# Attention loop of a graph network: larger lots of stored counts, score products kept in PSUM, one buffer of positions

## The diff under test

Three things are altered in the attention loop, and two places are moved to suit.

- The counts are kept in 32 places instead of 16, and SyncE stores them sixteen at a time instead of eight.
- The product of q and k is written back into the PSUM bank of q and summed from there. The two `prod` buffers go. TensorE may write the bank again once the sum is done, where it was the product before.
- `loc_row` has one buffer instead of two. The load of positions `k` is therefore issued when the one-hot matrix `k - 1` has been made, where it was `k - 2` before. Its place in SyncE's loop stays the same.

`q_n`, used before the loop, and one of the two `hots` buffers used after it lie elsewhere.

```diff
-        snaps = take(16 * P)
+        snaps = take(PLACES * P)                      # PLACES = 32
...
-                loc_row = [here(4 * PAIR).bitcast(BF) for _ in range(2)]
+                loc_row = here(4 * PAIR).bitcast(BF)
...
-                prod = [here(512) for _ in range(2)]
...
                         for t in range(-14, BATCHES + BEHIND + 3):
                             k = (t + 11) // 4
                             if (t + 11) % 4 == 0 and 0 <= k < 2 * GI:
-                                later(sp, hotT_done, k - 1)
-                                sp.dma_start(loc_row[k % 2], ...).then_inc(loc_in[k % 2], 16)
+                                later(sp, hotT_done, k)
+                                sp.dma_start(loc_row, ...).then_inc(loc_in, 16)
                             for n in counted_at(t - 2):
-                                if n % 8 == 7:
+                                if n % 16 == 15:
                                     sp.wait_ge(snapped, n + 1)
                                     for lo, hi in ((0, 112), (112, 125)):
-                                        sp.dma_start(... first_c + n - 7:first_c + n + 1 ...).then_inc(snap_out[n // 8 % 2], 16)
+                                        sp.dma_start(... first_c + n - 15:first_c + n + 1 ...).then_inc(snap_out[n // 16 % 2], 16)
...
                         def snapshot(n):
                             act.wait_ge(mm_c, n + 1)
-                            if n % 8 == 0:
-                                later(act, snap_out[n // 8 % 2], 32 * (n // 16))
-                            nc.scalar.copy(snaps[0:125, n % 16 * P:(n % 16 + 1) * P], bank[7][0:125, 0:P]).then_inc(snapped, 1)
+                            if n % 16 == 0:
+                                later(act, snap_out[n // 16 % 2], 32 * (n // PLACES))
+                            nc.scalar.copy(snaps[0:125, n % PLACES * P:(n % PLACES + 1) * P], bank[7][0:125, 0:P]).then_inc(snapped, 1)
...
                         def ask(b, i, at):
                             if i == 0:
                                 pe.wait_ge(hotT_done, b // 4 + 1)
-                                later(pe, prod_done, b - 1)
+                                later(pe, alpha_done, b - 1)
...
                         def one_hots_T(k):
-                            dve.wait_ge(loc_in[k % 2], 16 * (k // 2 + 1))
+                            dve.wait_ge(loc_in, 16 * (k + 1))
                             later(dve, q_done, 4 * k - 4)
-                            nc.vector.tensor_scalar(hot_T[k % 2], loc_row[k % 2], row_p, ...)
+                            nc.vector.tensor_scalar(hot_T[k % 2], loc_row, row_p, ...)
...
                                 dve.wait_ge(q_done, t + 1)
-                                later(dve, alpha_done, t - 1)
-                                nc.vector.tensor_tensor(prod[t % 2]..., bank[t % 2]..., kv[:, t % SLOTS, :, 0:D], ALU.mult).then_inc(prod_done, 1)
+                                nc.vector.tensor_tensor(bank[t % 2]..., bank[t % 2]..., kv[:, t % SLOTS, :, 0:D], ALU.mult).then_inc(prod_done, 1)
...
-                                nc.vector.tensor_reduce(alpha..., prod[t % 2]..., AX_X, ALU.add).then_inc(alpha_done, 1)
+                                nc.vector.tensor_reduce(alpha..., bank[t % 2]..., AX_X, ALU.add).then_inc(alpha_done, 1)
```

More of the change, by code:

```diff
@@ L56 @@
 BIGW = 43400
+PLACES = 32
 GROUPS = -(-N // 5)
@@ L60 @@
 CH2 = CI // 2
+LAST = (CH2 - 1) % 32
+assert CH2 % 16 == 0
 class Chain:
@@ L583, in build @@
         kv_n3 = kv_n.rearrange("p (t d) -> p t d", d=2 * D)
-        q_n = area(B1 + 16384, NT * D)
+        q_n = area(B1 + 16200, NT * D)
         ends = small[:, 0:2 * GI]
@@ L612, in conv_edges @@
                 slot_in = dma_sems(*[f"slot{k}" for k in range(SLOTS)])
-                loc_in = dma_sems("loc_in0", "loc_in1")
+                loc_in, = dma_sems("loc_in")
                 run_out = dma_sems("item_out0", "item_out1")
@@ L652, in _ @@
                             if (t + 11) % 4 == 0 and 0 <= k < 2 * GI:
-                                later(sp, hotT_done, k - 1)
-                                sp.dma_start(loc_row[k % 2], loc_tab[8 * k:8 * (k + 1), :].rearrange("(o i) e -> o (i e)", o=1).to_broadcast([P, 8 * PAIR])).then_inc(loc_in[k % 2], 16)
+                                later(sp, hotT_done, k)
+                                sp.dma_start(loc_row, loc_tab[8 * k:8 * (k + 1), :].rearrange("(o i) e -> o (i e)", o=1).to_broadcast([P, 8 * PAIR])).then_inc(loc_in, 16)
                             for n in counted_at(t - 2):
-                                if n % 8 == 7:
+                                if n % 16 == 15:
                                     sp.wait_ge(snapped, n + 1)
                                     for lo, hi in ((0, 112), (112, 125)):
-                                        sp.dma_start(snap_flat[lo:hi, first_c + n - 7:first_c + n + 1, :], snaps[lo:hi, (n - 7) % 16 * P:(n % 16 + 1) * P].rearrange("p (j l) -> p j l", l=P)).then_inc(snap_out[n // 8 % 2], 16)
+                                        sp.dma_start(snap_flat[lo:hi, first_c + n - 15:first_c + n + 1, :],
+                                                     snaps[lo:hi, (n - 15) % PLACES * P:(n % PLACES + 1) * P].rearrange("p (j l) -> p j l", l=P)).then_inc(snap_out[n // 16 % 2], 16)
                             j = (t - BEHIND - 2) // 2
@@ L665, in _ @@
                             sp.wait_ge(run_out[h], 16 * IT // 8)
-                            sp.wait_ge(snap_out[h], 32 * CH2 // 16)
+                            sp.wait_ge(snap_out[h], 32 * (CH2 // 16 // 2))
                     @block.scalar
@@ L723, in _ @@
                         if layer > 0:
-                            nc.tensor.matmul(bank[7][:, 0:P], ident[:, :], snaps[:, 15 * P:16 * P], start=True, stop=True, skip_group_check=True)
+                            nc.tensor.matmul(bank[7][:, 0:P], ident[:, :], snaps[:, LAST * P:(LAST + 1) * P], start=True, stop=True, skip_group_check=True)
                         pe.wait_ge(q_in, 32)
@@ L790, in one_hots_T @@
                         def one_hots_T(k):
-                            dve.wait_ge(loc_in[k % 2], 16 * (k // 2 + 1))
+                            dve.wait_ge(loc_in, 16 * (k + 1))
                             later(dve, q_done, 4 * k - 4)
-                            nc.vector.tensor_scalar(hot_T[k % 2], loc_row[k % 2], row_p, None, ALU.is_equal).then_inc(hotT_done, 1)
+                            nc.vector.tensor_scalar(hot_T[k % 2], loc_row, row_p, None, ALU.is_equal).then_inc(hotT_done, 1)
                         def count_hots(m):
@@ L807, in _ @@
                                 dve.wait_ge(q_done, t + 1)
-                                later(dve, alpha_done, t - 1)
-                                nc.vector.tensor_tensor(prod[t % 2].rearrange("p (k c) -> p k c", c=D), bank[t % 2][:, :].rearrange("p (k c) -> p k c", c=D),
+                                nc.vector.tensor_tensor(bank[t % 2][:, :].rearrange("p (k c) -> p k c", c=D), bank[t % 2][:, :].rearrange("p (k c) -> p k c", c=D),
                                                         kv[:, t % SLOTS, :, 0:D], ALU.mult).then_inc(prod_done, 1)
@@ L819, in _ @@
                                 nc.vector.tensor_reduce(alpha[t // 8 % 2].rearrange("p (s i h) -> p i s h", s=2, h=HEADS)[:, t % 8 * 2:t % 8 * 2 + 2, :, :],
-                                                        prod[t % 2].rearrange("p (i s h c) -> p i s h c", i=2, s=2, c=CH), AX_X, ALU.add).then_inc(alpha_done, 1)
+                                                        bank[t % 2][:, :].rearrange("p (i s h c) -> p i s h c", i=2, s=2, c=CH), AX_X, ALU.add).then_inc(alpha_done, 1)
                             if 0 <= b < BATCHES:
@@ L865, in conv_finish @@
                 fac = here(6 * HEADS)
-                hots = [area(B1 + 19700 + k * TB * 6 * P, TB * 6 * P).rearrange("p (c n) -> p c n", n=6 * P) for k in range(2)]
+                hots = [area(at, TB * 6 * P).rearrange("p (c n) -> p c n", n=6 * P) for at in (B0, B1 + 19700)]
                 rounds = [(6 * r, min(6 * r + 6, NT)) for r in range(-(-NT // 6))]
@@ L906, in _ @@
                         if layer == 1:
-                            ins_ = nc.tensor.matmul(bank[3][0:NT, 0:P], hi_pick, snaps[:, 15 * P:16 * P], start=True, stop=True)
+                            ins_ = nc.tensor.matmul(bank[3][0:NT, 0:P], hi_pick, snaps[:, LAST * P:(LAST + 1) * P], start=True, stop=True)
                         ins_.then_inc(from_pe, 1)
```

## What the kernel has to compute

```python
HEADS, CH, SCALE = 8, 16, 1 / sqrt(16)

def transformer_conv(x, src, dst, qw, qb, kw, kb, vw, vb, sw, sb):
    q = (x @ qw + qb).reshape(N, HEADS, CH)
    k = (x @ kw + kb).reshape(N, HEADS, CH)
    v = (x @ vw + vb).reshape(N, HEADS, CH)
    alpha = sum(q[dst] * k[src], axis=-1) * SCALE          # one score for each edge and head
    a = exp(alpha - segment_max(alpha, dst)[dst])
    a = a / segment_sum(a, dst)[dst]
    return segment_sum(v[src] * a[:, :, None], dst).reshape(N, 128) + x @ sw + sb

h = relu(transformer_conv(x, src, dst, ...first weights))
h = transformer_conv(h, src, dst, ...second weights)
x = layernorm(x + h)
x = layernorm(x + mean_over_neighbours(x))
x = layernorm(x + edge_network(x))                         # three rounds
return layernorm(x + graph_attention(x))
```

## Baseline

| what | value |
|---|---|
| median of three runs | 6586.8 us |
| profiled execution, its own time | 6581.3 us |
| span in the profile | 6579.6 us |
| VectorE busy | 4172.7 us, 63% |
| GpSimd busy | 4136.5 us, 63% |
| TensorE busy (matmuls) | 3319.8 us, 50% |
| ScalarE busy | 1503.5 us, 23% |
| gathers of k and v, line 635 | x1664, 1647.0 us busy, 990 ns each, 533.9 us idle before them |
| product of q and k, line 809 | x416, 689 ns each, 414.1 us idle before them, 370.8 of it ended by the gather's DMA |
| sum over channels, line 819 | x416, 679 ns each |

### Profiler output for the unedited kernel

The page is one execution under the profiler, slowest core; times in us unless marked ns, Lnnn a source line. Parts: engine busy times, 40 slices in busy tenths (PEclk is TensorE's granted clock), DMA queues, the critical chain, the costliest instruction groups (busy, mean ns, idle before and its releaser), DMA issues. The chain is left out here.

```text
span 6579.6 us, 52760 instructions
## 1 busy us (share of the span) xinstructions
PE 3319.8 (50%) x13794; PEld 2030.1 (31%) x13796; DVE 4172.7 (63%) x5389; ACT 1503.5 (23%) x3071; POOL 4136.5 (63%) x4239
## 2 busy tenths in 40 slices
PE   3477777746767776553333333333333333333263
PEld 2355555534555565231111111111111111111231
DVE  5577777766777777554555554555554555555598
ACT  0122222201222221002232322323232232322121
POOL 0477777726777775116777775777775777776220
PEclk7687777776787767775656556655666556665586
DMA  0476666627666664533333332333332333333241
GB/s 21 142 205 193 196 195 196 192 70 205 194 202 196 194 196 127 201 134 106 104 107 104 104 107 80 106 104 107 104 104 86 101 104 106 106 105 103 113 159 60
DMA packets 539815, 878.22 MB, mean 133 GB/s; under 512 B 85125, under 2 KB 382577, under 8 KB 531358
## 3 DMA queue, kind: packets, MB, share of 16 engines
q0 software_dynamic: 167968, 479.61, 24.9%
q1 hardware_dynamic: 371576, 395.35, 18.6%
HBM read 553.95 MB, written 320.67 MB: 133 GB/s over the span
## 5 line engine op out<-in xcount | busy, mean ns | idle before, releaser
L1241 POOL DMA_INDIRECT big<-h_tab,big x2352 | 2219.3, 944 | 811.5 <-issue 811.5
L1281 PE MATMUL psum<-big 128*128 128x512 f32 x1176 | 1085.5, 1079 | 1780.1 <-ACT big L1264 1779.7
L635 POOL DMA_INDIRECT big<-kv_tab,big x1664 | 1647.0, 990 | 533.9 <-issue 499.9
L1307 DVE TENSOR_TENSOR psum<-psum,big 128x1024 f32<-128x1024 f32 x294 | 555.6, 1890 | 1360.0 <-DMA big<-h_tab,big 1360.0
L1281 PEld LDWEIGHTS psum<-big 128*128 128x128 f32 x1176 | 343.5, 322 | 2358.2 <-ACT big L1264 2054.8
L1258 ACT COPY big<-big 128x1024 f32<-128x1024 f32 x294 | 563.4, 1916 | 2097.4 <-DVE big L1301 2097.4
L764 PE MATMUL psum<-big 128*128 128x136 f32 x3328 | 693.7, 359 | 505.6 <-DVE big L822 308.8
L764 PEld LDWEIGHTS psum<-big 128*128 128x128 f32 x3328 | 594.6, 252 | 601.5 <-issue 573.2
L674 ACT COPY big<-psum 125x128 f32<-125x128 f32 x1408 | 375.8, 267 | 1469.7 <-PE psum L720 1392.7
L1301 DVE TENSOR_TENSOR_SCAN big<-big,psum 128x1024 f32<-128x1024 bf16 x294 | 669.2, 2276 | 0.1
L712 PE MATMUL psum<-big 128*128 x4992 | 579.3, 262 | 106.3 <-DVE big L793 106.0
(11 more groups left out here) (389 smaller groups left out, 3294.6 us busy)
## 6 DMA issues: line engine op xcount, KB each, us to landing
run_tab<-big SPq DMA_DIRECT2D x294, 512.0 KB, 2.7
snap_tab<-big SPq DMA_DIRECT2D x176, 448.0 KB
item_tab<-big SPq DMA_DIRECT2D x208, 272.0 KB, 3.8
big<-loc_tab SPq DMA_DIRECT2D x104, 512.0 KB, 4.5
big<-h_tab,big POOLq DMA_INDIRECT x2352, 2.5
big<-kv_tab,big POOLq DMA_INDIRECT x1664, 3.4
snap_tab<-big SPq DMA_DIRECT2D x176, 52.0 KB
kv_tab<-big SPq DMA_DIRECT2D x10, 640.0 KB, 2.9
```

What stands on the lines that cost most here:

```text
L635: nc.gpsimd.indirect_dma_start(out=kv[:, b % SLOTS, k, :], out_offset=None, in_=kv_tab, in_offset=bass.IndirectOffsetOnAxis(ap=src_item[:, ...
L1241: nc.gpsimd.indirect_dma_start(out=got[j % RING][:, k * D:(k + 1) * D], out_offset=None, in_=h_tab, in_offset=bass.IndirectOffsetOnAxis(ap ...
L1281: ins_ = nc.tensor.matmul(bank[2 * (j % DEEP) + k][:, :], ea_T[j % DEEP], w_blocks[:, k * 512:(k + 1) * 512], start=True, stop=True)
L1307: nc.vector.tensor_tensor(by_feature(msg[j % DEEP]), by_feature(msg[j % DEEP]), got[j % RING].rearrange("p (t f) -> p f t", f=D), ALU.add) ...
```

## Timing with the edit

New time over old: 1.0555, so slower.

The kernel after took 6949.04 us (median of eight runs, 6944.06 to 6961.3), against 6585.21 us for the kernel before in the same session. The ratio is 1.0555 with a 95% interval of 1.0544 to 1.0567: 364 us slower.

What follows compares the result with a forecast made beforehand. GpSimd's gathers were taken to set the pace; VectorE's 16.7 + 0.2 + 5.8 = 22.7 us against 20.6 us gave some 185 us, cut to 150 us over 6587 us: 6740 us, range 6630 to 6860 us.

Steps and rivals of the forecast that it cites:

- GpSimd's gathers set the pace before: Attention loop: four gathers take about 5.1 us a step, 20.6 us in four steps, against about 16.7 us of VectorE's work.
- 3.9 us of air: VectorE's idle time ahead of the products, mostly for the gather: 0.98 us a step, 3.9 us in four.
- Less waiting of ScalarE for count stores: ScalarE's wait for count stores, 45.9 us in the stretch looked at, was held to be off the pacing path.
- Products in PSUM: VectorE's product and sum in PSUM: same length or a little longer, up to 0.3 us in four steps, a guess.
- Once in four steps VectorE stands behind its new matrix: VectorE waits for an item store held in SyncE's list until the one-hot matrix is made, 46 times a round.
- Each stall lasts 5.1 to 7.7 us: VectorE's stall: load's issue 0.34 us, item store's 0.38 us, sometimes counts, then the landing; about 5.8 us on average.
- The landing: Time for the item store to land, within VectorE's stall: 4.4 us, up to 6.0 us behind a large transfer.
- A lot of counts in between: Count stores sometimes standing between load and item store in SyncE's list, adding 1.01 us to VectorE's stall.
- The longest landing, 6.0 us: Upper figure for the item store's landing, taken as that of a store behind a large transfer.
- The excess over the air is the loss: Four steps: VectorE needs 22.7 us against GpSimd's 20.6 us; about 2 us lost 92 times, some 185 us.
- The further cut of the forecast to 150 us: Whole kernel: of some 185 us lost, part may be caught up, so 150 us was taken.

## Review

### Why the direction was right and the size wrong

The forecast was 6740 us with a range of 6630 to 6860 us; the time was 6949 us. The main cause: with one buffer, the load of positions waits four steps longer for the one-hot matrix of VectorE, while its place in SyncE's list of DMA issues is unchanged. The store of items behind it in the list is ready but not issued, and VectorE, which needs the ring place that this store frees, stands for 749.2 us that were not there before. The idle time that VectorE had before took up 382.4 us of this, and the rest, 367 us, is close to the loss of 364 us. With the load moved four steps down the list and nothing else altered, the kernel took 6584.93 us against 6580.77 us of before (ratio 1.0004, 0.9995 to 1.0014).

- **GpSimd's gathers set the pace before, and VectorE had 3.9 us of air, that is idle time, in four steps.** Right. VectorE's idle time ahead of the product of q and k was 414.1 us in 416 steps, 4.0 us in four, and 31.7 us of it is left after the change.
- **Less waiting of ScalarE for count stores is worth nothing.** Right in what it is worth. The wait grew from 77.1 us to 325.1 us rather than shrink, as the count stores stand in the same held-up list. With lots of eight from the 32 places and the rest of the change as it is, that wait was absent and the kernel took 6949.95 us, as with lots of sixteen. With the load moved down the list it was absent too, and the time was that of before.
- **Products in PSUM cost up to 0.3 us in four steps.** The guess, of which 0.2 us went into the sum, was high. The product went from 689 to 693 ns and the sum over channels from 679 to 684 ns, 0.04 us in four steps.
- **Once in four steps VectorE stands behind its new matrix, 92 times in all.** Right, the mechanism and the count: the profile has 93 waits for item stores, 92 of them right behind a new matrix. With the single buffer alone, without the other two parts, the kernel took 6961.52 us and had 90 of them, 731.8 us in all.
- **Each stall lasts 5.1 to 7.7 us, 5.8 us on average.** This is the step that failed. The stalls lasted 8.1 us on average (749.2 us in 93), and 2.3 us more in each of 93 is 214 us, about what the forecast was short by (209 us). Two terms were too small.
    - The landing was put at 4.4 us, the median of item stores in one stretch of the kernel before. Right behind the 512 KB load, VectorE went on 5.9 us after the store's issue, and such a stall lasted 6.3 us instead of 5.1 us. With the load issued after the store instead, 3.2 us passed from the store's issue, and the kernel took 6783.88 us: having the load in front of the store is 165 us of the loss.
    - A lot of counts in between was put at 1.01 us. Behind the load it held the item store's issue back to 3.6 us after the stall began, and 7.5 us more passed until VectorE went on, together 11.1 us instead of at most 7.7 us, in 34 of 93 stalls. With the load out of the way such a stall still lasted 9.6 us.
- **The longest landing, 6.0 us, is that of a store behind a large transfer.** Not so: the item store which landed in 6.0 us was issued at 1135.64 us, with nothing issued in the 4.3 us before it. Of the 104 item stores whose landing the trace of before tells, one was issued directly behind another transfer, and it already shows the larger price: 4.05 us from the load's issue to its own, and 5.7 us to its landing. SyncE's rows of it in the kernel before:

```profile
1046.43 0.34 SPq L654 DMA_DIRECT2D big<-loc_tab  x1
1046.81 3.63 SPq L659 DMA_DIRECT2D snap_tab<-big  x2
1050.48 0.56 SPq L663 DMA_DIRECT2D item_tab<-big  x1
```

- **The excess over the air is the loss.** Right as a sum: 93 x (8.1 - 4.0) us is 381 us, near the 364 us measured, where an excess of 2 us had given some 185 us. The further cut of the forecast to 150 us, as if some were caught up, had nothing behind it: GpSimd itself came to wait 450.3 us for VectorE, so nothing was left to catch up with.

The Trainium skill, page DMA: Bandwidth & Descriptors, section "Anatomy of one DMA — SWDGE (gpsimd) path", says that DMA engines do not wait on semaphores and that any such wait happens on the issuing sequencer before dispatch. The trace of the kernel after agrees on SyncE's side: where the matrix was made at 1119.55 us, neither the load nor the item store behind it was issued before. The load's issue began 0.03 us later and the item store's 0.38 us after the load's. The Trainium skill, the same page, section "Issuing engines are not separate DMA queues", says that transfers interleave on the same 16 engines whoever issues them. No run here tried the load from another engine's list; the 3.2 us against 5.9 us show only what a transfer ahead in the same list does.

### What to carry to other kernels

When a buffer is taken away, its next load waits for a later event. Here that wait had to be moved down the issuing engine's list to where the event happens, as everything behind it in the list waited too. Work out which of those later transfers somebody needs and by which step: here one line, the load four steps later, gave back 364 us. Price such a stall by transfers that were issued behind the same neighbours, even if the trace has only one, and not by the median of the line.

### What the runs showed of the hardware that was not expected

- The issue of a DMA from SyncE is not of fixed length, and the long one need not be the large one. A lot of counts goes in two stores, of 112 partitions (896 KB) and right behind it of 13 partitions (104 KB). In the kernel after the issue of the first took 0.5 us in the median and 1.4 us at the most, that of the second, smaller one 1.5 us at the least, 3.5 us in the median and 5.6 us at the most. With lots of eight the second took 0.6 us in the median. Whether that is room in a queue or the making of many short pieces was not tried apart.
- The time of the same 272 KB item store, from its issue to VectorE going on, was 3.2 us with nothing directly ahead in the list, 5.9 us behind a 512 KB load, and 7.5 us behind the load and a lot of counts (averages over 56, 58 and 34 stalls).
